# Local attention scores as two half-array products in two PSUM banks, with one copy of queries and keys

### What does this kernel compute?

```python
def attn_layer(x, Wqkv, qs, ksc, Wo):
    q, k, v = split_heads(x @ Wqkv)                # 16 heads of 64
    q, k = l2norm(q) * qs, l2norm(k) * ksc
    q = q * cos * scale + rotate_half(q) * sin * scale
    k = k * cos * inv + rotate_half(k) * sin * inv
    sim = einsum('bhwie,bhwje->bhwij', q, look_back(k)) * 8.0
    sim = where(mask, -finfo.max, sim)             # j > i or j < i - 32
    out = einsum('bhwij,bhwje->bhwie', softmax(sim), look_back(v))
    return out.reshape(b, n, 1024) @ Wo
```

### What does the change do?

The queries and keys of a group are taken from PSUM by one copy of 128x256 into `both_t`, with no zeros beside them. The scores are two products of 128 columns, one over partitions 0 to 63 (even head) and one over 64 to 127 (odd head), each into a bank of its own; the mask goes ahead of each as a product of 128 columns. Row minimum and exponent read the two banks. The order of the local layer's steps, their engines and their banks are written anew; the work of the other steps is the same.

```diff
 LOCAL_PLAN = {
...
-    "transpose_qk": (4052, 5308, 7037, 8951, 10585, 12339, 13548, 14634),
-    "mask": (5886, 6503, 7257, 9597, 11231, 13435, 14854, 15388),
-    "scores": (6048, 6611, 9171, 10805, 11813, 13768, 14962, 15826),
...
+    "transpose_qk": (3851, 5876, 7891, 9155, 10813, 12080, 13815, 14911),
+    "mask": (5030, 6835, 8161, 9375, 12315, 12955, 15131, 15771),
+    "scores": (5150, 7009, 9495, 10022, 12435, 13075, 15251, 15891),
...
 LOCAL_ENGINES = {
 
-    "turn_sum": "PDPPPPPD",
+    "turn_sum": "PPPPPDPD",
     "unit_norm": "DDDDDDDD",
     "copy_values": "AA",
-    "take_even": "AAAAAAAA",
-    "take_odd": "AAAAAAAD",
-    "take_queries": "AAAAAAAA",
-    "copy_probs": "AAAADAAA",
+    "take_both": "AAAAAAAA",
+    "copy_probs": "AAAAAAAA",
     "copy_heads": "ADAAAAAD",
 }
...
-    "scores": (0, 4, 7, 5, 7, 5, 4, 7),
...
+    "scores": (0, 4, 6, 4, 4, 0, 1, 4),
...
+    "scores_odd": (1, 5, 7, 5, 5, 1, 2, 5),
...
-        mask16 = sb("mask16", [P, GH, P], BF16)
+        mask16 = sb("mask16", [P, P], BF16)
...
-        keys_t = sb("keys_t", [P, DEEP, GH, P])
+        both_t = sb("both_t", [P, DEEP, 2, P])
...
+        def both_taken(blk, g):
+
+            return (both_t[:, (G * blk + g) % DEEP].rearrange("p k n -> p (k n)"),
+                    ps[:, bank(blk, "transpose_qk", g), 0:2 * P])
+
+        def score_banks(blk, g):
+
+            return sorted((bank(blk, "scores", g), bank(blk, "scores_odd", g)))
...
             def mask(blk, g):
-                n = G * blk + g
-
-                if 0 < blk < LAST:
-                    if blk == 1 and g == 0:
-                        pe.wait_ge(c16_sb, 2)
-                    bank_read(blk, "scores", g)
-                    pe.matmul(ps[:, bank(blk, "scores", g), 0:GH * P], ident16[:], mask16[:], start=True, stop=False)
-                    return
-                pe.wait_ge(p_sb, GH * (n - 1))
+                if blk == 1 and g == 0:
+                    pe.wait_ge(c16_sb, 2)
+                for step in ("scores", "scores_odd"):
+                    bank_read(blk, step, g)
+                    pe.matmul(ps[:, bank(blk, step, g), 0:P], ident16[:], mask16[:], start=True, stop=False)
...
-                pe.matmul(ps[:, bank(blk, "scores", g), 0:GH * keys], left, right, start=not 0 < blk < LAST, stop=True)\
-                    .then_inc(s_ps, 1)
+                made(pe, "take_both", blk, g)
+                for h, found in enumerate(score_banks(blk, g)):
+                    r = slice(HD * h, HD * h + HD)
+                    mm = pe.matmul(ps[:, found, 0:P], both_t[r, n % DEEP, 0, :], both_t[r, n % DEEP, 1, :], start=False, stop=True)
+                mm.then_inc(s_ps, 1)
...
-            def take_even(blk, g):
+            def take_both(blk, g):
                 turned_back(act, blk, g)
-                act.activation(*keys_taken(blk, g, 0), ACT.Copy).then_inc(shared_sb["take_even"]["A"], 1)
-
-            def take_odd(blk, g):
-                turned_back(act, blk, g)
-                act.activation(*keys_taken(blk, g, 1), ACT.Copy).then_inc(shared_sb["take_odd"]["A"], 1)
-
-            def take_queries(blk, g):
-                turned_back(act, blk, g)
-                keys_first(act, "A", blk, g)
-                act.activation(*queries_taken(blk, g), ACT.Copy).then_inc(shared_sb["take_queries"]["A"], 1)
+                act.activation(*both_taken(blk, g), ACT.Copy).then_inc(shared_sb["take_both"]["A"], 1)
...
                 for h in range(GH):
-                    found = ps[:, bank(blk, "scores", g), h * keys:(h + 1) * keys]
+                    found = ps[:, score_banks(blk, g)[h], 0:P] if blk else ps[:, bank(0, "scores", g), h * keys:(h + 1) * keys]
...
-                found = ps[:, bank(blk, "scores", g), 0:GH * keys].rearrange("p (h k) -> p h k", h=GH)
+                if blk:
+                    low, high = score_banks(blk, g)
+                    found = ps[:, low:high + 1:high - low, 0:P]
+                else:
+                    found = ps[:, bank(0, "scores", g), 0:GH * keys].rearrange("p (h k) -> p h k", h=GH)
```

More of the change, by code:

```diff
@@ L63 @@
 LOCAL_PLAN = {
-    "project": (0, 426, 852, 1278, 1704, 2130, 3410, 7827),
-    "transpose_qk": (4052, 5308, 7037, 8951, 10585, 12339, 13548, 14634),
-    "mask": (5886, 6503, 7257, 9597, 11231, 13435, 14854, 15388),
-    "scores": (6048, 6611, 9171, 10805, 11813, 13768, 14962, 15826),
-    "transpose_probs": (8353, 8605, 11449, 13215, 15496, 16252, 16912, 17682),
-    "weigh_values": (9705, 10145, 12775, 14194, 16472, 17242, 18122, 18562),
-    "transpose_heads": (11339, 15716, 17132, 17902, 18012, 19002, 19544, 19870),
@@ L72 @@
[L72 to L92, removed]
+    "project": (0, 426, 852, 1278, 1704, 2130, 5450, 10322),
+    "transpose_qk": (3851, 5876, 7891, 9155, 10813, 12080, 13815, 14911),
+    "mask": (5030, 6835, 8161, 9375, 12315, 12955, 15131, 15771),
+    "scores": (5150, 7009, 9495, 10022, 12435, 13075, 15251, 15891),
@@ new lines @@
+    "transpose_probs": (7566, 9795, 11192, 12735, 14251, 15551, 17181, 17621),
+    "weigh_values": (8538, 11517, 13375, 14471, 16301, 16741, 18057, 18497),
+    "transpose_heads": (11957, 16191, 17401, 17511, 18937, 19047, 19589, 19727),
+    "output": (14035, 17841, 19157, 19373, 19837, 20053, 20269, 20485),
+    "square": (632, 1058, 1484, 1910, 2336, 3171, 6595, 11014),
+    "copy_values": (3832, 7388),
+    "take_both": (4382, 6302, 8390, 9581, 11344, 12506, 14561, 15337),
+    "exponent": (6888, 8683, 10514, 11637, 13454, 14061, 16270, 16854),
@@ new lines @@
+    "copy_probs": (8097, 10221, 12799, 13161, 14854, 15977, 17607, 18047),
+    "copy_heads": (12273, 16728, 18340, 18528, 19253, 19441, 19905, 20043),
+    "turn_cos": (1387, 2050, 3045, 5034, 6360, 7686, 9012, 11937),
+    "sum_squares": (1056, 2714, 4040, 4371, 7355, 9344, 9675, 12600),
+    "turn_sin": (1719, 2382, 3708, 4703, 6029, 6692, 8349, 12269),
+    "turn_sum": (2592, 4328, 6063, 7799, 9535, 11077, 12308, 13935),
+    "unit_norm": (3377, 5366, 7023, 8681, 10338, 11606, 13272, 14393),
@@ L93 @@
+    "minimum": (5697, 8018, 10007, 10745, 12941, 13604, 15757, 16397),
+    "invert_sums": (10670, 14267, 14922, 15117, 16947, 17388, 18703, 19144),
+    "divide_heads": (11408, 14725, 15192, 15390, 17190, 17631, 18946, 19387),
+    "head_norms": (1554, 3290, 5025, 6761, 8497, 10232, 11270, 13099),
+    "project_values": (2772, 4176),
+    "exp_table": (4675,),
+    "residual": (2556,),
 }
 LOCAL_ENGINES = {
-    "turn_sum": "PDPPPPPD",
+    "turn_sum": "PPPPPDPD",
     "unit_norm": "DDDDDDDD",
@@ L109 @@
 LOCAL_BANKS = {
-    "project": (0, 1, 2, 4, 5, 6, 1, 0),
-    "project_values": (7, 7),
-    "transpose_qk": (0, 2, 2, 2, 2, 6, 2, 6),
-    "scores": (0, 4, 7, 5, 7, 5, 4, 7),
-    "transpose_probs": (5, 4, 1, 0, 2, 5, 4, 7),
-    "weigh_values": (6, 4, 1, 0, 2, 0, 2, 7),
-    "transpose_heads": (6, 1, 5, 1, 4, 0, 2, 0),
+    "project": (0, 1, 2, 4, 5, 6, 2, 1),
+    "project_values": (0, 7),
+    "transpose_qk": (1, 4, 1, 1, 2, 0, 2, 0),
+    "scores": (0, 4, 6, 4, 4, 0, 1, 4),
+    "transpose_probs": (0, 2, 6, 2, 4, 6, 0, 4),
+    "weigh_values": (0, 7, 6, 5, 7, 6, 0, 4),
+    "transpose_heads": (2, 0, 1, 2, 2, 1, 2, 4),
+    "scores_odd": (1, 5, 7, 5, 5, 1, 2, 5),
 }
@@ L210, in stood_before @@
     banks = LOCAL_BANKS if blk else FIRST_BANKS
-    opened = [("scores" if name == "mask" else name, h) for name, h in
+    masked = {"mask": ("scores", "scores_odd")}
+    opened = [(tile, h) for name, h in
               due(blk, ("project_keys", "project", "project_values", "transpose_qk", "mask" if blk else "scores", "transpose_probs",
-                        "weigh_values", "transpose_heads"), "PE")]
+                        "weigh_values", "transpose_heads"), "PE") for tile in masked.get(name, (name,))]
     same = [(name, h) for name, h in opened[:opened.index((step, g))] if banks[name][h] == banks[step][g]]
@@ L378, in build @@
         key_of = values_a[:].rearrange("c h d -> c (h d)")[:, 0:CTX + P]
-        flat_values = keys_t[:].rearrange("p e h n -> p (e h n)")[:, 0:27 * (LAST_BLOCK + 1)].rearrange("p (b j d) -> p b j d", j=3, d=HC + 1)
+        flat_values = both_t[:].rearrange("p e h n -> p (e h n)")[:, 0:27 * (LAST_BLOCK + 1)].rearrange("p (b j d) -> p b j d", j=3, d=HC + 1)
         late_probs_t, early_probs_t = (tile[:].rearrange("p e h n -> p (e h) n") for tile in (probs, probs_t))
@@ L672, in bank_read @@
                 follower = {"project_keys": "scores", "project": "transpose_qk" if blk else "scores", "project_values": "weigh_values",
-                            "transpose_qk": "scores", "scores": "transpose_probs", "transpose_probs": "weigh_values",
+                            "transpose_qk": "scores", "scores": "transpose_probs", "scores_odd": "transpose_probs", "transpose_probs": "weigh_values",
                             "weigh_values": "transpose_heads", "transpose_heads": "output"}
-                opened = "mask" if blk and step == "scores" else step
```

(31 more changed lines are left out.)

### Where does the old version spend its time?

One profiled execution on the slowest core, in us unless ns is written; L12 is line 12 of the kernel. 1 busy time (PEld: TensorE's weight loads), 2 busy tenths in 40 slices (PEclk: granted clock), 3 DMA queues, 4 the chain that ended last, 5 costly groups with the idle time before them and its releaser, 6 DMA issues.

```text
span 235.6 us, 4642 instructions; the slowest of 8 cores (231.4 to 235.6 us)
## 1 busy us (share of the span) xinstructions
PE 226.7 (96%) x1508; PEld 184.7 (78%) x1508; DVE 158.9 (67%) x546; ACT 153.3 (65%) x497; POOL 89.9 (38%) x114
## 2 busy tenths in 40 slices
PE   7899999999999999999999999999999999899995
PEld 3598667898588976799678995889858987679995
DVE  2176399846997479954999459984799655453332
ACT  2275479946997579955999559985699584432111
POOL 5026099135970059400891029800595000000000
PEclk9999999999999999999999999999999999998888
DMA  5999999999470000700034000510000000000000
GB/s 117 239 301 322 317 366 337 325 343 324 166 261 29 0 0 1 269 1 3 0 88 183 0 0 3 216 52 4 0 0 0 4 0 0 3 0 3 0 0 11
DMA packets 6152, 25.26 MB, mean 107 GB/s; under 512 B 860, under 2 KB 2204, under 8 KB 5490
## 3 DMA queue, kind: packets, MB, share of 16 engines
q1 hardware_dynamic: 5618, 24.37, 30.6%
q10 hardware_dynamic: 512, 0.61, 1.6%
HBM read 24.92 MB, written 0.07 MB: 106 GB/s over the span
## 4 chain that ended last, share of the span: by engine, by line
PE 63%; DVE 18%; ACT 12%; DMA 3%; issue 2%; ACTq 0%; DVEq 0%
PE ps L816 9%; PE ps L992 7%; PE ps L784 6%; PE ps L851 5%; ACT probs L1104 4%; DVE sumsq L1358 4%; PE ps L795 4%; DVE rot_cos L1338 4%; DVE rot_sin L1351 4%; PE ps L1002 4%; PE ps L876 4%; DMA wqo_a<-in_wqo_a 3%; PE ps L827 3%; DVE turned L1366 3%; PE ps L871 2%
## 5 line engine op out<-in xcount | busy, mean ns | idle before, releaser
L1231 POOL TENSOR_TENSOR rnorm<-sumsq,minus_half 128x4 f32<-128x4 f32 x48 | 48.9, 1023 | 29.9 <-DVE sumsq L1358 29.9
L1104 ACT ACTIVATE probs<-ps,row_min 128x128 f32<-128x128 f32 (+1 forms) x112 | 33.6, 366 | 1.7 <-DVE row_min L1404 1.4
L1215 POOL TENSOR_TENSOR rstd<-moments,minus_half 128x1 f32<-128x1 f32 x10 | 5.6, 558 | 75.1 <-DVE moments L1445 53.9
L784 PE MATMUL ps<-keys_t,queries_t 128*128 128x256 f32 x96 | 29.8, 392 | 0.5
L816 PE MATMUL ps<-values,probs_t 128*128 128x65 f32 x192 | 26.5, 267 | 0.0
L1219 POOL TENSOR_TENSOR rot_cos<-rot_cos,rot_sin 128x256 f32<-128x256 f32 x36 | 26.4, 734 | 0.0
L816 PEld LDWEIGHTS ps<-values,probs_t 128*128 128x128 f32 x192 | 24.7, 191 | 1.9 <-ACT probs_t L1109 1.1
L726 PE MATMUL ps<-wqkv,x_shift_t 128*128 128x256 f32 x96 | 24.6, 389 | 0.8 <-ACT probs L1104 0.3
L726 PEld LDWEIGHTS ps<-wqkv,x_shift_t 128*128 128x128 f32 x96 | 17.2, 189 | 7.1 <-ACT probs L1104 2.5
L1404 DVE TENSOR_REDUCE row_min<-ps 128x2 f32<-128x256 f32 (+1 forms) x56 | 22.4, 405 | 0.5 <-PE ps L784 0.5
L795 PE MATMUL ps<-const,probs 128*128 128x128 f32 (+1 forms) x112 | 21.7, 278 | 0.2
(11 more groups left out here) (194 smaller groups left out, 478.0 us busy)
## 6 DMA issues: line engine op xcount, KB each, us to landing
wqkv<-in_wqkv SPq DMA_DIRECT2D x5, 1536.0 KB, 28.5
wqkv<-in_experts SPq DMA_DIRECT2D x8, 768.0 KB, 6.8
wo_w<-in_wo_w SPq DMA_DIRECT2D x6, 853.0 KB, 19.5
wqkv<-in_wqkv SPq DMA_DIRECT2D x2, 512.0 KB, 11.3
w_full<-in_w_full SPq DMA_DIRECT2D x6, 128.0 KB, 25.2
row<-in_row SPq DMA_DIRECT2D x1, 578.0 KB, 9.7
wkv_a<-in_wkv_a SPq DMA_DIRECT2D x4, 128.0 KB, 6.4
wqo_a<-in_wqo_a ACTq DMA_DIRECT2D x2, 256.0 KB, 8.4
```

Of the source, the lines that this page charges most:

```text
L784: pe.matmul(ps[:, bank(blk, "scores", g), 0:GH * keys], left, right, start=not 0 < blk < LAST, stop=True)\
L1104: act.activation(probs[:, n % DEEP, h, 0:keys], found, ACT.Exp, bias=row_min[:, n % DEEP, h:h + 1], scale=-1.0).then_inc(p_sb, 1)
L1231: pool.tensor_tensor(rnorm[:, m % DEEP], sumsq[:, m % DEEP], minus_half[:], ALU.pow).then_inc(rn_sb, 1)
```

### How long did it take before?

| | before |
|---|---|
| time, median of 3 runs | 236.51 us (236.23 to 237.6) |
| profiled execution, its own time | 237.43 us |
| span of its slowest core | 235.6 us |
| PE busy, share of the span | 226.7 us, 96% |
| DVE busy | 158.9 us, 67% |
| ACT busy | 153.3 us, 65% |
| POOL busy | 89.9 us, 38% |
| chain that ended last | PE 63%, DVE 18%, ACT 12%, DMA 3%, issue 2% |

### Faster or slower?

The edit cost 3.8% of the run time.

The changed kernel takes 246.62 us (median of 10 runs; the kernel before has 237.67 us over 10 runs): ratio 1.0378, 95% interval 1.0336 to 1.0419. It is 8.95 us slower. Medians here are over all runs, while ratios and intervals leave out the runs in which one die was over 1% longer at a lower granted clock or the time was over 1.5% above the kernel's fastest.

The account below looks back on a forecast made before the run. No engine had much room in a local layer (VectorE, ScalarE and TensorE all nearly full), so 0.35 us a layer was counted, times six 2.1 us: 236.5 - 2.1 = 234.4 us, between 231.5 and 237.2 us.

Parts of the forecast that it names:

- The copies: ScalarE: three copies, 0.82 us, become one of 386 ns; 3.5 us a layer saved, 0.35 us counted with the new order.
- Side by side: TensorE's split scores: 0.44 us in sequence, about 0.22 us if halves run together; 1.7 us a layer at best.
- The step that failed first: TensorE's switch from whole array to halves and back: not in the 2.1 us saving, only in the slower case.
- the rival: Array switch empties TensorE's pipeline: 0.17 us twice in 48 groups, 16 us, a quarter counts: 238.5 us; 15 in 100.
- The second step: TensorE's two new score products: four 128-column records, 0.44 us one behind the other, no gain against 0.43 us before.
- The third step: Local layer's step order: buffers freed in a new order share in the 0.35 us a layer saved.

### Why was the prediction wrong?

The prediction was 234.4 us, faster, with a range of 231.5 to 237.2 us; the kernel took 246.62 us against 237.67 us. On cores with the full granted clock (1.000) a local layer grew from 27.62 to 28.95 us. Three kernels on the way from one to the other split that 1.33 us into four terms, each the difference of two kernels (us a layer, at full clock; six layers):

| term | layer from, to | a layer | six layers |
|---|---|---|---|
| one copy for three, old order | 27.62, 27.25 | -0.37 | -2.2 us |
| new order, banks and engines of the steps | 27.25, 28.05 | +0.80 | +4.8 us |
| two 128-column products and masks for one of each | 28.05, 28.42 | +0.37 | +2.2 us |
| 64 rows for 128 in the score products | 28.42, 28.95 | +0.53 | +3.2 us |

The main cause is thus TensorE's stream, not the copies: the split of the scores costs 0.90 us a layer with all that belongs to it (5.4 us), and the order and banks written for it another 0.80 us (4.8 us). The one copy pays back 2.2 us. The terms were taken one after another, so where they act on one another the shares could differ; the price of half the array, taken in both orders, was the same (2.18 and 2.19 us a layer).

**The copies: right in kind, and in size by luck.** I had three copies of 0.82 us in all replaced by one of 0.386 us, and of the 3.5 us a layer that ScalarE would save only 0.35 us on the path, since VectorE was busy for 18.41 us of a 20.60 us stretch. The kernel before with that copy alone went from 27.62 to 27.25 us a layer, 0.37 us, and the new copy lasts 382 ns. But the 0.35 us was judged and not worked out, and it was to hold for the copy and a new order together. The 3.5 us was too much: ScalarE's busy time fell from 153.3 to 137.7 us with the copy alone, 2.6 us a layer, and to 142.2 us in the changed kernel, 1.85 us a layer, where one copy of probabilities a layer moved to ScalarE as well.

**Side by side: the halves do work at once, but the step did not halve.** I said that the scores could give back up to 1.7 us a layer if the halves worked side by side, with 0.22 us a group in place of 0.44 us. With both products moved onto the same half, the layer grew from 28.95 to 30.61 us: 1.66 us. Against the whole array little is left of it: the scores take 0.42 us a group on two halves, 0.50 us as the same two products over all 128 rows, and 0.43 us as the one product of before, and the masks ahead of the halves and the transposes behind them take 0.08 and 0.07 us more than around the same products on all rows.

**The step that failed first: the price of the switch was left out of the sum.** I had it only as the rival, as 0.17 us of lost overlap twice a group (16 us), took a quarter of it as on the path, and gave it 15 in 100. The kernel before with nothing changed but its score product on 64 instead of 128 rows took 29.80 us a layer, 2.18 us more: 0.27 us a group, 13 us in all. So the gross price was sized about right (0.34 us a group for 0.27 us measured), and its share on the path was not: in that kernel TensorE's steps grew by 0.20 us from the scores to the next instruction and by 0.09 us into the scores, 0.29 us in all, and 0.27 us of it lengthened the layer. The sign follows from the two measured sizes: 0.27 us out for 0.21 us in, 0.53 us a layer for the halves. A change of the array's shape around every product has to save more than the switch takes, and two 128-column passes side by side save too little. (The Trainium skill, TensorEngine Tiling (Array Packing), Key Properties, says that a change of tiling mode drains the engine and that tiles run in parallel. The traces agree with both, at 0.27 us gross a round trip and 1.66 us a layer returned.)

**The second step: the two products themselves were priced at nothing.** I took four 128-column records as equal to two of 256, 0.44 us. On the whole array they take 0.50 us against 0.43 us. Putting two 128-column products and masks over all rows in place of one of each took the layer from 28.05 to 28.42 us, 0.37 us more. Four loads of weights go with them instead of two, and a load is hardly shorter for having fewer rows: 184 ns with 64 rows, 191 ns with 128. (The Trainium skill, TensorE: Matmul & The Clock Gate, LDWEIGHTS (loading the stationary operand), says the time goes by columns and not by rows; the two numbers agree.) That the loads are what makes the four records longer was not tested.

**The third step: the new order was counted as a help.** The prediction let the buffers freed in a new order share in the 0.35 us. With the one copy in both and the same work on TensorE, the old order takes 27.25 us a layer and the new one 28.05 us. I read the order only as a list of numbers; what it costs is not in any duration, it is in which result each instruction then waits for. In the new order TensorE has one wait of 0.6 us ahead of a mask in each layer (0.5 us in the changed kernel), where the old order's longest there is 0.2 us. It comes from the banks: the group's scores take the bank that its own queries and keys are still being copied from, and the second product's bank is freed only 0.05 us later. The old order has a wait of 0.3 us ahead of a projection instead. Which waits make up the whole 0.80 us stays open, and so does the share of the steps that changed their engine. Whether a different order would suit the half-array products better was not tried.

What is left: the six layers explain 8.0 us of the 8.95 us between the medians; the full-clock spans differ by 8.2 us. The rest was not separated. On the slowest core of the profiled execution the granted clock is 1.00 in the layers (54 to 190 us) of both kernels, and behind them 0.92 before and 0.89 after.

### What carries over to other kernels?

Price what surrounds a matmul that uses another part of the array than its neighbours: here each round trip cost 0.27 us and opened weight loads that are otherwise hidden, while two 128-column f32 products side by side gave back 0.21 us. Keep such products together, or leave the shape alone. Where a static order is written anew together with an instruction, run the instruction in the old order too: here the one part that helped (one copy for three, -2.2 us) was hidden behind an order and banks that cost 4.8 us.

### What did the runs show of the hardware?

Two products on the two halves of the array start less than 0.01 us apart and share their time: their step is 0.42 us, against 0.64 us for both on one half. Passes over the same half follow one another after 0.11 us, as on the whole array. On the way in and out, the weight load starts with the product (98.53 and 98.95 us) and not 0.11 us ahead of it, as the masks' load does (98.22 us for 98.33 us). A half-array product alone thus costs more than a full one of the same columns, 0.63 us against 0.43 us from its start to the next instruction.
